# Split-precision attention: which part of a split operand each matmul waits for

### What is the reference?

```python
k = jnp.einsum('ihd,bpd->biph', W_K, x)
q = jnp.einsum('ihd,bpd->biph', W_Q, x)
v = jnp.einsum('ihd,bpd->biph', W_V, x)
scores = jnp.einsum('biph,biqh->biqp', k, q)
mask = jnp.tril(jnp.ones((pos, pos), dtype=x.dtype))
masked = scores * mask - jnp.float32(10000000000.0) * (1.0 - mask)
attn = jax.nn.softmax(masked / jnp.sqrt(jnp.float32(d_head)), axis=-1)
z = jnp.einsum('biqp,biph->biqh', attn, v)
z_flat = jnp.transpose(z, (0, 2, 1, 3)).reshape(b, pos, -1)
out = jnp.einsum('df,bqf->bqd', W_O, z_flat)
```

### What does the change do?

`Value` waits for `p_hi` and issues its two products with `p_hi` first, then waits for `p_lo` and issues the product with it. `Out` does the same with `z_hi` and `z_lo`. `RowMax` waits for the high parts of its queries and keys instead of the low ones; `Score`, which uses both, now waits for the low parts of its block of keys itself, at every fourth tile. The number of matmuls and of weight loads is the same.

```diff
--- before.py
+++ after.py
@@ -819,7 +819,7 @@
                         op = mm3(dst, wqk_hi[:, par, w, c, :], wqk_lo[:, par, w, c, :],
                                  xT_hi[:, c, cols], xT_lo[:, c, cols], c == 0, c == DC - 1)
                     op.then_inc(aux_full, 1)
-                    made[job.which, job.head, job.b] = job.aux
+                    made[job.which, job.head, job.b] = job
                 elif isinstance(job, ProjectV):
                     pe.wait_ge(wv_ready, job.pair + 1)
                     if job.pair == 0:
@@ -836,7 +836,7 @@
                     if (job.head, job.g, job.c) not in made:
                         made[job.head, job.g, job.c] = job.aux
 
-                        pe.wait_ge(aux_free, max(made["q", job.head, job.g], made["k", job.head, job.c]) + 1)
+                        pe.wait_ge(aux_hi, max(made["q", job.head, job.g].ev, made["k", job.head, job.c].ev) + 1)
                     w = P * (job.q + 1) if job.c == job.g else BW
                     nc.tensor.matmul(dst[:, 0:w], qT_hi[:, job.g, job.q * P:(job.q + 1) * P],
                                      kT_hi[:, k_slot(job.head, job.c), 0:w], start=True, stop=True)\
@@ -844,6 +844,9 @@
                 elif isinstance(job, Score):
                     n, c0 = job.n, columns(job)
 
+                    if job.kt % TB == 0:
+                        pe.wait_ge(aux_free, max(made["q", job.head, job.g].aux,
+                                                 made["k", job.head, job.kt // TB].aux) + 1)
                     pe.wait_ge(seeded, n + 1)
                     dst = st[n % SCORE_BANKS][:, c0:]
                     slot, tile = k_slot(job.head, job.kt // TB), slice(P * (job.kt % TB), P * (job.kt % TB + 1))
@@ -855,12 +858,14 @@
                     gi, k = job.head * NB + job.g, n % PROBS
                     if job.head % 2 == 0 and job.kt == TB * job.g:
                         pe.wait_ge(aux_free, made["v", job.head // 2, job.kt // TB] + 1)
+                    pe.wait_ge(hi_ready, n + 1)
+                    dst, last = zb[gi % 2][:, c0:], job.kt == TB * (job.g + 1) - 1
+                    cols = slice(P * (job.head % 2), P * (job.head % 2 + 1))
+                    nc.tensor.matmul(dst, v_hi[:, job.kt, cols], p_hi[:, k, c0:], start=job.kt == 0, stop=False)
+                    nc.tensor.matmul(dst, v_lo[:, job.kt, cols], p_hi[:, k, c0:], start=False, stop=False)
                     pe.wait_ge(lo_ready, n + 1)
-                    dst = zb[gi % 2][:, c0:]
-                    cols = slice(P * (job.head % 2), P * (job.head % 2 + 1))
-                    op = mm3(dst, v_hi[:, job.kt, cols], v_lo[:, job.kt, cols], p_hi[:, k, c0:],
-                             p_lo[:, k, c0:], job.kt == 0, job.kt == TB * (job.g + 1) - 1)
-                    if job.kt == TB * (job.g + 1) - 1:
+                    op = nc.tensor.matmul(dst, v_hi[:, job.kt, cols], p_lo[:, k, c0:], start=False, stop=last)
+                    if last:
                         op.then_inc(z_full, 1)
                 elif isinstance(job, Route):
                     if job.b == job.half == 0:
@@ -900,11 +905,15 @@
                     op.then_inc(aux_full, 1)
                 elif isinstance(job, Out):
                     pe.wait_ge(wo_ready, job.gi // GROUPS + 1)
-                    pe.wait_ge(z_lo_ready, job.gi + 1)
+                    pe.wait_ge(z_hi_ready, job.gi + 1)
+                    head = job.gi % GROUPS // NB
                     for k in range(2):
                         tile = slice((2 * job.half + k) * P, (2 * job.half + k + 1) * P)
-                        op = mm3(dst[:, k * D:(k + 1) * D], z_hi[:, tile], z_lo[:, tile],
-                                 wo_hi[:, job.gi % GROUPS // NB, :], wo_lo[:, job.gi % GROUPS // NB, :])
+                        half = dst[:, k * D:(k + 1) * D]
+                        nc.tensor.matmul(half, z_hi[:, tile], wo_hi[:, head, :], start=True, stop=False)
+                        nc.tensor.matmul(half, z_hi[:, tile], wo_lo[:, head, :], start=False, stop=False)
+                        pe.wait_ge(z_lo_ready, job.gi + 1)
+                        op = nc.tensor.matmul(half, z_lo[:, tile], wo_hi[:, head, :], start=False, stop=True)
                     op.then_inc(aux_full, 1)
```

### What does the profiler show before the change?

The page is one execution under the profiler, slowest core; times in us unless marked ns, Lnnn a source line. Parts: engine busy times, 40 slices in busy tenths (PEclk is TensorE's granted clock), DMA queues, the critical chain, the costliest instruction groups (busy, mean ns, idle before and its releaser), DMA issues.

```text
span 1387.4 us, 23197 instructions
## 1 busy us (share of the span) xinstructions
PE 1355.0 (98%) x7340; PEld 1156.6 (83%) x7340; DVE 1254.3 (90%) x2636; ACT 1100.5 (79%) x2459; POOL 892.7 (64%) x765
## 2 busy tenths in 40 slices
PE   5999999999999999999999999999999999999997
PEld 3788888888788888888888887988888888888987
DVE  6789998999899998989989999899989999889988
ACT  2688887888788897788877888788878889778675
POOL 5456784567566674666745777556766658476566
PEclk9999999999999999999999999999999999999999
DMA  3100001010100101100010000100011000010103
GB/s 99 32 16 16 16 9 46 9 17 16 31 24 9 24 8 32 31 17 8 17 39 17 16 16 8 47 9 17 15 32 24 16 17 9 23 36 16 24 9 107
DMA packets 30137, 33.74 MB, mean 24 GB/s; under 512 B 11072, under 2 KB 17728, under 8 KB 30016
## 3 DMA queue, kind: packets, MB, share of 16 engines
q1 hardware_dynamic: 30016, 32.26, 9.7%
HBM read 30.02 MB, written 2.23 MB: 23 GB/s over the span
## 4 chain that ended last, share of the span: by engine, by line
PE 81%; DVE 13%; ACT 3%; issue 2%; POOL 1%; DMA 0%; ACTq 0%; DVEq 0%
PE ps L327 25%; PE ps L329 24%; PE ps L328 24%; PE ps L841 7%; DVE p_lo L662 5%; DVE partmax L709 3%; PE ps L898 2%; DVE acc L751 1%; DVE z_lo L731 1%; ACT p_hi L604 1%; POOL acc L484 1%; DVE sums L735 1%; ACT ps L574 0%; ACT z_hi L609 0%; ACT probs L603 0%
## 5 line engine op out<-in xcount | busy, mean ns | idle before, releaser
L514 POOL TENSOR_TENSOR colsum<-colsum,probs 128x512 f32<-128x512 f32 (+3 forms) x512 | 640.0, 1250 | 207.9 <-ACT probs L603 176.1
L662 DVE TENSOR_TENSOR p_lo<-probs,p_hi 128x512 fp32r<-128x512 f32 (+3 forms) x640 | 576.3, 905 | 12.8 <-ACT p_hi L604 11.6
L603 ACT ACTIVATE probs<-ps 128x512 f32<-128x512 f32 (+3 forms) x640 | 345.6, 540 | 179.7 <-PE ps L329 174.8
L604 ACT ACTIVATE p_hi<-ps 128x512 fp32r<-128x512 f32 (+3 forms) x640 | 346.3, 541 | 0.0
L574 ACT ACTIVATE ps<-maxrow 128x512 f32<-128x512 f32 (+3 forms) x576 | 315.3, 547 | 0.0
L709 DVE TENSOR_REDUCE partmax<-ps 128x1 f32<-128x512 f32 x384 | 255.5, 679 | 2.7 <-PE ps L841 2.5
L327 PE MATMUL ps<-p_hi,v_hi 128*128 128x512 f32 (+3 forms) x640 | 238.0, 372 | 5.0 <-DVE p_lo L662 3.8
L327 PE MATMUL ps<-qT_hi,kT_hi 128*128 128x512 f32 (+3 forms) x640 | 237.8, 371 | 0.0
L329 PE MATMUL ps<-qT_hi,kT_lo 128*128 128x512 f32 (+3 forms) x640 | 233.0, 364 | 0.0
L328 PE MATMUL ps<-qT_lo,kT_hi 128*128 128x512 f32 (+3 forms) x640 | 232.9, 364 | 0.0
L328 PE MATMUL ps<-p_lo,v_hi 128*128 128x512 f32 (+3 forms) x640 | 232.8, 364 | 0.0
(11 more groups left out here) (115 smaller groups left out, 2337.2 us busy)
## 6 DMA issues: line engine op xcount, KB each, us to landing
spread<-max_dram SPq DMA_DIRECT2D x64, 256.0 KB, 3.9
wraw<-wqk_dram SPq DMA_DIRECT2D x16, 256.0 KB, 3.6
acc<-x_dram SPq DMA_DIRECT2D x4, 512.0 KB, 6.3
wraw<-wv_dram SPq DMA_DIRECT2D x8, 256.0 KB, 5.1
wraw<-wo_dram SPq DMA_DIRECT2D x8, 256.0 KB, 3.1
out_dram<-acc SPq DMA_DIRECT2D x8, 256.0 KB, 2.4
max_dram<-rowmax SPq DMA_DIRECT2D x64, 2.0 KB, 1.4
maxrow<-x_dram SPq DMA_DIRECT2D x2, 512.0 KB, 3.8
```

The lines of the kernel that those rows point to most:

```text
L514: nc.gpsimd.tensor_tensor(total[:, c0:], total[:, c0:], tile[:, c0:], ALU.add)\
L603: nc.scalar.activation(probs[:, k, c0:], src, ACT.Exp, scale=SCALE).then_inc(probs_ready, 1)
L604: nc.scalar.activation(p_hi[:, k, c0:], src, ACT.Exp, scale=SCALE).then_inc(hi_ready, 1)
L662: nc.vector.tensor_tensor(p_lo[:, k, c0:], probs[:, k, c0:], f32(p_hi[:, k, c0:]), ALU.subtract)\
```

### What were the times without the change?

| | before |
|---|---|
| time, median of 3 runs | 1389.03 us (1389.02 to 1389.19) |
| profiled execution: its time, its span | 1389.27 us, 1387.4 us |
| TensorE matmuls busy (PE) | 1355.0 us, 98% |
| TensorE weight loads busy (PEld) | 1156.6 us, 83% |
| VectorE busy (DVE) | 1254.3 us, 90% |
| ScalarE busy (ACT) | 1100.5 us, 79% |
| GpSimd busy (POOL) | 892.7 us, 64% |
| granted TensorE clock, mean | 0.997 |

### What happened to the run time?

New time over old: 0.9965, so close to no change.

| | before | after |
|---|---|---|
| time, median | 1389.32 us (11 runs, 1388.76 to 1391.08) | 1385.33 us (11 runs, 1382.45 to 1385.91) |
| ratio, 95% interval | | 0.9965 [0.9956, 0.9973] |
| span of the profiled execution | 1387.4 us | 1383.7 us |
| instructions in the program | 23197 | 23357 |

The kernel became faster by 0.35% (0.27% to 0.44%), 4 to 6 us. 160 instructions were added, and they are neither matmuls nor loads: all busy groups have the counts of before.

What follows compares the result with a forecast made beforehand. The prediction took TensorE to bound the kernel almost everywhere (81% of the chain), with VectorE 13% where its queue falls behind. Its sum was 1389.0 - 9 (Value) - 1 (q and k low parts) = 1379 us, range 1371 to 1387 us.

Steps and rivals of the forecast that it cites:

- Value gains 9 us, and VectorE caps it: At Value's waits for p_lo: two products ahead of the wait save about 9 us, limited where VectorE is behind.
- the ceiling: At Value: if all 39 waits for p_lo were independent, 0.46 us each gives 18 us of the 19.4 us waited.
- The share that was kept: At Value: TensorE gains 0.46 us once per stretch with VectorE behind; two waits to a stretch, so about 9 us.
- the repayment: After a Value gain, TensorE waits longer at the next p_lo or for a bank that a maximum still holds.
- The wait for q and k low parts gives 1 us: At the maxima: of 6.4 us waited for q and k low parts, still needed by following scores, 1 us is gained.
- Added waits are free: In TensorE's stream: a satisfied added wait sits inside the 0.23 us between starts and costs nothing.
- the way to the other side: Rival: some 900 added waits cost TensorE about 15 ns each, 13 us back, ending at 1392 us; slower given 0.04.
- The output product gains next to nothing: At the output product: next to no gain, since no wait for z_lo is among the profile rows.

### Why was the prediction right in its direction and two and a half times too large?

The main cause of what was measured: TensorE waits for p_lo where VectorE is late, and putting two products ahead of the wait doesn't make VectorE faster. Lost time is told here by spacings: the time from one matmul's start to the next, beyond the median for that pair of shapes in the kernel before. The new order took 13.8 of the 14.8 us away that were lost at Value, and 9.9 us came back elsewhere, among them 1.4 us for the waits that the change added in front of scores; the kernel became 4.0 us faster. Three measurements and one reading of the trace show it. With the reorder at Value alone the kernel took 1382.89 us against 1388.42 us; with only the maxima and the scores changed it took 1390.49 us; and with 384 of the maxima's reductions cut to a quarter of their columns, both orders took the same time, 1370.91 and 1370.89 us. In the kernel before, at the 32 Values that started over 0.1 us late behind their p_lo, VectorE had begun that p_lo 2.2 us (median) after the p_hi that it needs was written.

**Value gains 9 us, and VectorE caps it: right in kind, the term was too large; this is the step that failed.** The forecast took 39 waits of 0.46 us, 18 us, as the ceiling, assumed two waits to each stretch in which VectorE is behind, and kept half. The reorder alone gave 5.5 us by the medians (4.2 to 7.6 us by the interval). The ceiling was too high: the 19.4 us that weight loads waited partly overlap the matmul in flight, and Value lost 14.8 us by spacings, of which the reorder alone took 14.1. Half of that is 7 us. The share that was kept, assumed without a source as one in two, is 5.5 of 14.1 us by the medians, two parts in five; from 200 to 1200 us of the traces it is 5.6 of 11.6 us, one in two. So the share is not shown to be wrong, and the ceiling is. The forecast had the repayment at the next p_lo or at a bank that a maximum still holds. It came at the shared banks for the most part: past the first 60 us, with the reorder at Value alone, 7.1 us came back, 3.4 at the matmuls of the maxima, 1.5 at the projections of q and k, 1.3 at the scores and 0.9 at the output. In the stretch that the traces show, 0.30 us was won at a Value at 192.5 us and 0.31 us lost at a matmul of the maxima 9 us later, with VectorE's instructions back to back between the two in both kernels.

**The wait for q and k low parts gives 1 us: not found.** With the maxima and scores alone changed, the kernel was 0.6 to 3.1 us slower. Of the 6.4 us of those waits before, 0.3 us lie behind the first 60 us. In that stretch the maxima lost 6.9 us before and 5.9 us with this edit, which may be the gain that was forecast, but other columns moved as much from one trace to the next (the transposes of x 11.2 and 10.1 us, which this edit doesn't touch). Whether anything of it is kept stays open: the kernel before alone varied from 1387.44 to 1390.54 us on one chip.

**Added waits are free: wrong.** The forecast held that a wait that is met hides in the 0.23 us between two starts, and named 15 ns for each of some 900 waits as the way to the other side, a price that no row gave (the code adds 1056 waits: 640 in Value, 256 in the output product, 160 in front of scores). Neither is what the runs show. Only 160 of the added waits became instructions, those in front of every fourth score; they cost 9 ns each, 1.4 us, and the kernel that had all the waits without the early start took 1391.05 us against 1388.42 us. The second waits inside Value and the output product went along with the matmul behind them, added no instruction, and no cost at them is seen: in that kernel Value lost 14.4 us by spacings, as against 14.8 us.

**The output product gains next to nothing: held.** By spacings its losses were 4.0 us before and 5.2 us after.

Forecast: 9 + 1 - 0 = 10 us. Measured in parts, by medians: 5.5 for Value and -2.1 for the maxima and the scores with their added waits, together 3.4 us; the whole change measured 4.0 us. The time of 1385.33 us lies inside the stated range of 1371 to 1387 us because the range was wide: all three sizes were off on the same side.

### What carries over to other kernels?

Before an engine's wait is hidden, look at the engine that it waits for: if that one's instructions stand back to back up to the wait, part of the slack is asked back at the next buffer that the late engine holds (here about half), and less work on the late engine is worth more (18 us here, with 101 us less of VectorE's work). Take the ceiling of such a gain from the spacing of the starts and not from the waits of the weight loads (14.8 us against 19.4 us here). Where a wait moves from a rare job to a frequent one, count the instructions of the program: the 160 waits that became instructions of their own cost TensorE 9 ns each though they were met. A change made of several parts can hold one that costs: the reorder at Value alone gained 5.5 us and the whole change 4.0 us. Their intervals overlap, and the added waits, 1.4 us by the spacings, account for the difference.

### What did the runs show of the hardware?

A wait in TensorE's stream that is already met, when it stands as an instruction of its own in front of a score, stretched the spacing of the matmuls around it by 9 ns in the mean (160 places, in two kernels, against the kernel before).

The same VectorE subtraction took very different times. Four groups of VectorE in the kernel before, all 128x512 (behind the first bar, busy us and the mean of one in ns):

```profile
L662 DVE TENSOR_TENSOR p_lo<-probs,p_hi 128x512 fp32r<-128x512 f32 x448 | 465.6, 1042 | 12.4 <-ACT p_hi L604 11.6
...
L703 DVE TENSOR_TENSOR v_lo<-ps,v_hi 128x512 fp32r<-128x512 f32 x64 | 44.1, 689 | 24.9 <-ACT v_hi L588 24.2
L703 DVE TENSOR_TENSOR kT_lo<-ps,kT_hi 128x512 fp32r<-128x512 f32 x64 | 44.0, 687 | 26.5 <-ACT kT_hi L588 26.3
...
L731 DVE TENSOR_TENSOR z_lo<-ps,z_hi 128x512 fp32r<-128x512 f32 x64 | 43.9, 686 | 8.0 <-ACT z_hi L609 7.2
```

The last three read one operand from PSUM; p_lo reads both from SBUF. Of the 448 p_lo, 51 ran while GpSimd ran nothing, and took 659 to 695 ns; the 397 that overlapped an instruction of GpSimd took 659 to 1791 ns, 1088 ns in the mean. The subtractions with an operand in PSUM took 657 to 694 ns whether GpSimd ran or not. So a VectorE subtraction of two SBUF operands is held up by GpSimd here, and one that reads PSUM is not; GpSimd was busy for 64% of the span, mostly with its own sums of two tiles. The mean of p_lo over all shapes rose from 905 to 967 ns when the reductions between its calls became shorter. At 681 ns, the median of those that ran alone, the 448 would take about 160 us less, an estimate; no run here took GpSimd's work away, so what that is worth to the kernel is not shown. The Trainium skill, "SBUF — State Buffer", section "SBUF: two separate sides", says that an operation of VectorE with two inputs in SBUF and one of GpSimd take a shared pair of ports by an exclusive lock, the later one waiting for the whole instruction. The trace agrees in which subtractions became longer.

TensorE's clock fell to its lower level (1.2 GHz) for parts of the first 50 us in all kernels, and differently from one execution to the next. In the kernel before it was busy for 2.71 of the 5 us from 25 to 30 us, and the next 5 us had 0.66 of the full clock; in the changed kernel it was 2.45 us and then 0.59. In these windows of TensorE (us, busy, matmuls, granted clock, DMA share, GB/s) of before

```profile
35.00:40.00 5.00, 3.58 (x14) 1.00 0.00 0
40.00:50.00 10.00, 8.76 (x49) 1.00 0.21 54
```

and after

```profile
35.00:40.00 5.00, 4.19 (x11) 0.73 0.00 0
40.00:50.00 10.00, 9.43 (x43) 0.83 0.23 54
```

the changed kernel ran at 0.73 and 0.83 of full speed where the other had all of it, and did fewer matmuls in more busy time. Over the runs of the kernel before on one chip, those with a mean clock of 0.997 took 1387.4 to 1388.1 us and those with 0.995 took 1388.1 to 1390.5 us, so times of one kernel differ by about 2 us with it, half of what the change gained.
